# Ending a recurrence: late squares summed by TensorE, one group normalised by GpSimd, and 28 keep-warm matmuls of the routing stage left out

**Profile.** How to read it: one execution, slowest core, us unless ns; L and a number is a source line. 1 busy time by engine, 2 the same in 40 slices (tenths; PEclk the granted TensorE clock), 3 DMA queues, 4 the chain that set the end, 5 groups by cost and what they waited for, 6 DMA issues and landing times. The chain is left out here.

```text
span 1345.3 us, 25879 instructions
## 1 busy us (share of the span) xinstructions
PE 1181.2 (88%) x9691; PEld 928.8 (69%) x9691; DVE 803.7 (60%) x1851; ACT 583.2 (43%) x1472; POOL 521.3 (39%) x568
## 2 busy tenths in 40 slices
PE   6999997798999999988699999995899999779854
PEld 4666666798999999963355656564677777667533
DVE  4666666411122122277899999995676776532886
ACT  3445442121111211155577777772334444334544
POOL 0111111232333333253688888883222121020757
PEclk9999999899999999998799999997999999899975
DMA  4111100788888888379000000002000040037601
GB/s 141 45 48 33 49 13 14 288 330 350 329 320 323 330 318 325 117 200 282 1 0 1 1 1 1 1 1 82 13 10 10 13 193 1 1 130 262 186 5 60
DMA packets 82716, 162.31 MB, mean 121 GB/s; under 512 B 42976, under 2 KB 61536, under 8 KB 76576
## 3 DMA queue, kind: packets, MB, share of 16 engines
q1 hardware_dynamic: 63776, 114.44, 24.9%
q0 software_dynamic: 10224, 44.05, 8.6%
q10 hardware_dynamic: 8592, 2.16, 0.7%
HBM read 134.28 MB, written 26.35 MB: 119 GB/s over the span
## 5 line engine op out<-in xcount | busy, mean ns | idle before, releaser
L936 PE MATMUL banks<-rowsT,w_up 128*128 128x128 f32 x1716 | 199.7, 276 | 0.7 <-DMA w_up<-in_up_w 0.7
L936 PEld LDWEIGHTS banks<-rowsT,w_up 128*128 128x128 f32 x1716 | 196.4, 193 | 1.0 <-DMA w_up<-in_up_w 1.0
L1468 PEld LDWEIGHTS banks<-ys,ident 128*128 128x128 f32 x992 | 126.2, 192 | 95.6 <-POOL ys L1864 64.9
L1860 POOL TENSOR_TENSOR ys<-xT_d,q_by_time 128x1024 f32<-128x1024 f32 x63 | 149.2, 2368 | 37.6 <-ACT xT_d L1598 37.6
L1468 PE MATMUL banks<-ys,ident 128*128 128x64 f32 x992 | 135.0, 291 | 17.5 <-POOL ys L1864 17.4
L1459 PE MATMUL banks<-made,ident 128*128 128x512 f32 x256 | 138.3, 622 | 10.8 <-DVE made L1794 10.8
L1694 ACT ACTIVATE banks<-banks,rate 128x256 f32<-128x256 f32 x256 | 104.0, 444 | 69.3 <-DVE made L1789 69.3
L1107 DVE TENSOR_TENSOR hT<-banks,silu 64x128 f32<-64x128 f32 x39 | 11.0, 283 | 167.6 <-ACT silu L995 167.6
L950 PE MATMUL banks<-w_down,hT 128*128 128x256 f32 x468 | 107.5, 379 | 0.6 <-DVE res L1117 0.6
L1792 DVE TENSOR_REDUCE banks<-made 128x32 f32<-128x544 f32 x128 | 93.1, 728 | 4.4
L878 POOL DMA_DIRECT2D w_down<-in_down_w x39 | 22.4, 574 | 189.3 <-PE banks L950 181.2
(11 more groups left out here) (322 smaller groups left out, 2348.2 us busy)
## 6 DMA issues: line engine op xcount, KB each, us to landing
w_up<-in_up_w SPq DMA_DIRECT2D x39, 1408.0 KB, 5.9
w_down<-in_down_w POOLq DMA_DIRECT2D x39, 768.0 KB, 5.2
inter<-res_x SPq DMA_DIRECT2D x16, 512.0 KB, 3.1
back<-inter SPq DMA_DIRECT2D x15, 512.0 KB, 4.1
patches<-in_patches SPq DMA_DIRECT2D x16, 384.0 KB, 3.3
f<-in_f SPq DMA_DIRECT2D x6, 1024.0 KB, 11.5
ys<-token_rows SPq DMA_DIRECT2D x16, 256.0 KB, 2.9
xn_rows<-xn_all SPq DMA_DIRECT2D x16, 128.0 KB, 1.7
```

Source lines behind the costliest of these rows:

```text
L936: ins = pe.matmul(out[:, m * P:(m + 1) * P], w[:, c, m * P:(m + 1) * P], x[:, c, :], start=(c == 0), stop=(c == 1))
L1468: ins = pe.matmul(o_sum[t % 2], ident[:, :], products[t % 2][:, :, :, n], start=(n == 0), stop=(n == FOLDED - 1))
L1860: pool.tensor_tensor(qs[:, :, :, :], Sc[(t + 1) % 2][:, :, :, :], bcast(qt[:, t, :, :], 2, HD), ALU.mult).then_inc(sem("qs_made"), 1)
```

**Timings so far.**

| what | before |
|---|---|
| median of 3 runs (lowest to highest) | 1346.96 us (1340.47 to 1353.21) |
| the profiled execution's own time | 1346.96 us |
| span of the profile | 1345.3 us |
| mean granted clock of TensorE | 0.958 |
| busy: PE / DVE / ACT / POOL | 1181.2 / 803.7 / 583.2 / 521.3 us |
| keep-warm matmuls in the routing stage | 232.41 to 239.24 us, and 245.90 to 249.42 us |
| first expert tile starts | 249.70 us |
| squares of late tokens on ScalarE, 704 and 128 elements | 0.85 and 0.31 us |
| their sums on VectorE | 1.39 and 0.28 us |
| mean of a chunk out of PSUM (L1606) | 0.35 us |
| store of group 0 issued, first load of it issued | 921.99 us, 924.64 us |
| TensorE's first instruction behind the barrier | 928.03 us |

**Reference program.**

```python
    def _L0_ffn_ref(x, norm_scale, w_router, w_up, w_down):
        ...
        scores = jnp.einsum('bsd,ed->bse', xn, w_router)
        _, ids = jax.lax.top_k(scores, TOP_K)
        ...
        h = val * jax.nn.silu(gate)
        y = jnp.einsum('bseh,edh->bsed', h, w_down)
    ...
    def _L1_attn_ref(...):
        ...
        def step(S, inp):
            qt, kt, vt, at, bt = inp
            Sd = at[..., None, None] * S
            u = vt - jnp.einsum('bhk,bhkv->bhv', kt, Sd)
            Sn = Sd + bt[..., None, None] * kt[..., None] * u[:, :, None, :]
            o = jnp.einsum('bhk,bhkv->bhv', qt, Sn)
            return (Sn, o)
        ...
        o = o * jax.lax.rsqrt(jnp.mean(o * o, -1, keepdims=True) + EPS)
        o = o.reshape(b, n, d) * norm_w
        return o @ Wo
```

**Modification.** The two bursts of keep-warm matmuls in the routing stage go. At the end of the recurrence, tokens 51 to 61 become a fourth chunk, which ScalarE squares as it does the others and TensorE sums with 16 matmuls into PSUM; ScalarE takes its mean out, then squares the last two tokens, whose squares VectorE sums. The early guess now stands behind the fourth chunk's square. GpSimd multiplies group 3 and VectorE groups 0 to 2.

```diff
--- before.py
+++ after.py
@@ -955,7 +955,6 @@
         m = both[:, :, :].rearrange("p t e -> p (t e)")
         pe.matmul(rank_bank, const["before"][:, :], m, start=True, stop=True)
         pe.matmul(total_bank, const["ones"][:, :], m, start=True, stop=True).then_inc(sem("ranks"), 1)
-        keep_warm(pe, banks[:, 7, 0:P], ident[:, :], 18)
         pe.wait_ge(sem("pair_named"), 1)
         pe.wait_ge(sem("lane_named"), 1)
         for i in range(PAIRS):
@@ -965,7 +964,6 @@
                 ins = pe.matmul(NAMES, row_hot[:, i, :], named[:, n, i, :], start=(i == 0 and n == 0),
                                 stop=(i == PAIRS - 1 and n == 1))
         ins.then_inc(sem("names"), 1)
-        keep_warm(pe, banks[:, 7, 0:P], ident[:, :], 10)
         turn_rows(0)
         turn_rows(1)
         up(0)
@@ -1244,9 +1242,9 @@
 
 
 YS = 4
-CUTS = (0, 17, 34, 51)
-IN_STEPS = len(CUTS) - 1
-LASTS = ((CUTS[-1], TOK - 2), (TOK - 2, TOK))
+CUTS = (0, 17, 34, 51, TOK - 2)
+CHUNKS_O = len(CUTS) - 1
+IN_STEPS = CHUNKS_O - 1
 LAST = TOK - CUTS[-1]
 FOLDED = HD // 2
 SUM_PARTS = ((0, 3), (3, 6), (6, 9), (9, 12), (12, 14), (14, HD))
@@ -1309,9 +1307,7 @@
     prod = flat[:, 0:n_prod].rearrange("p (g v k) -> p g v k", g=CG, v=HD)
     outer = by_state(flat[:, n_prod:n_prod + n_outer])
     squares = w[:, :, :].rearrange("p c n -> p (c n)")[:, 0:HD * CG * CUTS[1]].rearrange("p (d n) -> p d n", d=HD)
-    n_last = CG * HD * (TOK - 2 - CUTS[-1])
-    last_squares = [flat[:, n_prod + n_outer + a:n_prod + n_outer + b].rearrange("p (g d t) -> p g d t", g=CG, d=HD)
-                    for a, b in ((0, n_last), (n_last, CG * HD * LAST))]
+    last_squares = flat[:, n_prod + n_outer:n_prod + n_outer + CG * HD * LAST].rearrange("p (g d t) -> p g d t", g=CG, t=LAST)
     products = [by_state(front["ys"][:, 2 * i:2 * i + 2, :, :].rearrange("p n k d -> p (n k d)")) for i in range(2)]
 
     def state(b):
@@ -1321,7 +1317,7 @@
     o_sum = [banks[:, b, 0:CG * HD].rearrange("p (g v) -> p g v", g=CG) for b in (5, 7)]
     u = banks[:, 4, 0:CG * HD].rearrange("p (g v) -> p g v", g=CG)
     halves = [slice(2 * h, 2 * h + 2) for h in range(2)]
-    summed_early, summed_late = slice(0, CUTS[-1]), slice(CUTS[-1], TOK)
+    summed_early, summed_late = slice(0, CUTS[IN_STEPS]), slice(CUTS[IN_STEPS], TOK)
     outs = [chains[n].rearrange("g (b h) (d t) -> g h d b t", h=HEADS, d=HD) for n in "qkv"]
 
     def o_n2(n):
@@ -1540,6 +1536,8 @@
             for n in range(IN_STEPS):
                 if 0 <= t - CUTS[n + 1] - 6 < len(SUM_PARTS):
                     sum_squares(n, t - CUTS[n + 1] - 6)
+        for part in range(len(SUM_PARTS)):
+            sum_squares(IN_STEPS, part)
 
     def scalar(act):
         def norm(t):
@@ -1617,10 +1615,6 @@
                 act.wait_ge(sem("o_summed"), n)
             act.square(chunk_squares(n).rearrange("p d (g t) -> p g d t", g=CG),
                        o[:, :, :, CUTS[n]:CUTS[n + 1]]).then_inc(sem("o_squared"), 1)
-
-        def square_last(n):
-            a, b = LASTS[n]
-            act.square(last_squares[n], o[:, :, :, a:b]).then_inc(sem("last_squared"), 1)
 
         norm(0)
         norm(1)
@@ -1708,12 +1702,13 @@
                 if t == CUTS[n + 1] + 6 + len(SUM_PARTS):
                     mean_out(n)
         store_out(TOK - 3)
+        square_out(IN_STEPS)
         act.wait_ge(sem("on_mean"), IN_STEPS)
         guess(summed_early, 1)
-        act.wait_ge(sem("o_made"), TOK - 2)
-        square_last(0)
+        mean_out(IN_STEPS)
         act.wait_ge(sem("last_o"), 2)
-        square_last(1)
+        act.square(last_squares, o[:, :, :, CUTS[-1]:TOK]).then_inc(sem("last_squared"), 1)
+        act.wait_ge(sem("on_mean"), CHUNKS_O)
         act.wait_ge(sem("on_x"), 1)
         guess(summed_late, 2)
         first_loads(act)
@@ -1805,16 +1800,16 @@
         ins.then_inc(sem("last_o"), 1)
         dve.wait_ge(sem("qs_made"), TOK - 1)
         dve.tensor_reduce(o[:, :, :, last - 1], products[(last - 1) % 2], AX.X, ALU.add).then_inc(sem("last_o"), 1)
-        for n, (a, b) in enumerate(LASTS):
-            dve.wait_ge(sem("last_squared"), n + 1)
-            once.mark(dve.tensor_reduce(n2[:, :, a:b], last_squares[n].rearrange("p g d t -> p g t d"), AX.X, ALU.add))
+        dve.wait_ge(sem("last_squared"), 1)
+        ends = n2[:, :, CUTS[-1]:TOK]
+        once.mark(dve.tensor_reduce(ends, last_squares.rearrange("p g d t -> p g t d"), AX.X, ALU.add))
         once.settle()
-        ends = n2[:, :, summed_late]
         dve.tensor_scalar(ends, ends, 1.0 / HD, 1e-6, ALU.mult, ALU.add).then_inc(sem("on_x"), 1)
         dve.wait_ge(sem("on_guess"), 2)
         newton(n2[:, :, summed_late], rn[:, :, summed_late], tmp[:, :, summed_late])
+        starts_free(dve, sem("rn_late"), 1)
         dve.wait_ge(sem("rn_early"), 1)
-        for g in range(CG):
+        for g in range(CG - 1):
             dve.tensor_tensor(o[:, g, :, :], o[:, g, :, :], bcast(rn[:, g, :], 1, HD), ALU.mult
                               ).then_inc(sem(f"normed_o{g}"), 1)
 
@@ -1872,6 +1867,11 @@
         pool.tensor_scalar(z, z, -0.5, 1.5, ALU.mult, ALU.add).then_inc(sem("rn_parts"), 1)
         pool.wait_ge(sem("rn_parts"), 3)
         pool.tensor_tensor(y, y, z, ALU.mult).then_inc(sem("rn_early"), 1)
+        pool.wait_ge(sem("rn_early"), 1)
+        pool.wait_ge(sem("rn_late"), 1)
+        g = CG - 1
+        pool.tensor_tensor(o[:, g, :, :], o[:, g, :, :], bcast(rn[:, g, :], 1, HD), ALU.mult
+                           ).then_inc(sem(f"normed_o{g}"), 1)
 
     return {"early_loads": early_loads, "sync": sync, "tensor": tensor, "scalar": scalar, "vector": vector,
             "gpsimd": gpsimd}
```

**Outcome.** Slower: a run takes 0.52% more time than it did.

| | before | after |
|---|---|---|
| median of 20 runs (lowest to highest) | 1347.42 us (1337.58 to 1353.70) | 1353.78 us (1343.82 to 1359.89) |
| ratio after to before, 95% interval | | 1.0052 (1.0034 to 1.0072), that is +7.0 us (4.6 to 9.7) |
| the profiled execution's own time, span | 1346.96, 1345.3 us | 1355.69, 1354.0 us |
| mean granted clock of TensorE | 0.958 | 0.947 |

What follows compares the result with a forecast made beforehand. The prediction took waits for row names and gathered rows to bound the expert layer's start, and serial steps the recurrence's end. 0.5 + 3.0 - 0.3 = +3.2 us on 1346.96 gave 1350 us, range 1342 to 1357.

Steps and rivals of the forecast that it cites:

- Keep-warm matmuls: First expert tile: first up projection slows from 5.08 to about 8 us, the wait for weights hides 2.9: +0.5 us.
- Sums by TensorE: End of the recurrence: sixteen slices summed in about 3.9 us, then serial small steps, delay the late guess: +3.0 us.
- Group 3 on GpSimd: Multiplies after the late guess: VectorE's 4.63 us shorten by 1.2, last store and barrier come about 0.3 us earlier.
- The rival that I named: First two or three expert tiles: clock stays at 1.2 GHz, each 5 to 8 us longer, near 1365 us; chance 0.04.

**Why the prediction was right in direction and short in size.**

I forecast +3.2 us, within 1%; measured were +7.0 us (interval 4.6 to 9.7), ratio 1.0052. The forecast sum lies below that interval. The range of 1342 to 1357 us held the median of 1353.78 because it was as wide as the spread of single runs, not because the sum was right. The main cause is the end of the recurrence: from the last copy of outputs to TensorE's first instruction behind the barrier the changed kernel took 17.35 us, against 12.11. With that part of the change alone the kernel was 1.0034 times as long as before (1.0006 to 1.0062); with the 28 keep-warm matmuls left out alone, 1.0000 times (0.9972 to 1.0029).

- **Keep-warm matmuls, forecast +0.5 us.** The mechanism held: without them the first up projection began at 1.2 GHz (granted clock 0.50) and took 5.96 us in the kernel with that part alone and 6.95 in the changed one, instead of 5.08. The 8 us of the forecast were too many, and as added up they left nothing: 8 less 5.08 less the 2.9 hidden. The 0.5 needs the turning of the next rows in between as well (0.41 us). The second projection waited for its weights in either case, and began 26.65 and 26.8 us after the first rank matmul, against 27.0. The term is about zero.
- **Sums by TensorE, forecast +3.0 us.** The late guess started 3.12 us later after the last copy than before. That the small square queues behind the mean held: with the square put ahead of it, the guess came 0.37 us after the sums and not 1.15. The 16 sums were put at 3.9 us and took 4.25, and that they came so near is partly luck. The row that the figure came from, four weight loads in 0.53 us, gives 4.2 by plain proportion. And that row stood at full clock, while the clock fell to half 3.1 us after these sums began: missed was that it can fall while they run. In four other kernels with the same sums it fell 2.7, 2.7, 1.7 and 1.5 us after their begin, and they took 4.59, 4.63, 5.53 and 5.70 us: the earlier it fell, the longer they took. In these kernels the term is 3.5 to 4.4 us by the same count; a kernel's profile shows one execution, so how often each length comes isn't known.
- **Group 3 on GpSimd, forecast -0.3 us. This is the step that failed.** I took the two engines to multiply side by side, 1.2 us off VectorE. The runs showed the opposite: while both worked, VectorE's three multiplies took 5.64 us and GpSimd's one 3.37. With GpSimd held back until VectorE had ended they took 3.50 and 2.34. The middle one of VectorE's three took 3.36 us, and it ended about 1.1 us after GpSimd's. The DMA queue that stores the groups stood behind group 2, so its load of group 0 left 4.8 us after the store of group 0, not 2.7, and the last store and the barrier came later still. From VectorE's first multiply to the barrier it was 9.30 us, against 7.29: +2.0. Undoing this one part in the changed kernel gave 7.40, and doing it alone in the kernel before gave 9.37. The Trainium skill states it as a rule, in "SBUF — State Buffer", section "Who interferes with whom": a VectorE instruction with two SBUF inputs contends with a GpSimd instruction that reads SBUF. By the Trainium skill, "SBUF — State Buffer", section "Summary: rules for kernel authors", the second one to issue "fully blocks" until the first finishes. The trace agrees, with the lengths above: each multiply of both engines reads `o` and `rn` from SBUF.

That VectorE must read both operands from SBUF for this wasn't tried by a run, but the trace of the changed kernel holds a contrast (line, engine, tiles, count, busy us, mean ns of one):

```profile
L1855 POOL TENSOR_TENSOR ys<-xT_d,q_by_time 128x1024 f32<-128x1024 f32 x63 | 149.3, 2369 | 36.7 <-ACT xT_d L1596 36.7
...
L1789 DVE TENSOR_TENSOR made<-kb,banks 128x512 f32<-128x512 f32 x128 | 87.9, 687 | 4.4
L1784 DVE TENSOR_TENSOR made<-banks,ka 128x512 f32<-128x512 f32 x128 | 87.5, 683 | 2.8 <-POOL kb L1827 2.4
```

In the recurrence GpSimd multiplies two operands from SBUF, while VectorE multiplies with one of its operands in PSUM (`banks`). There the two overlap and neither grows: GpSimd's 63 took 2352 to 2383 ns, near the 2.34 us that its multiply of group 3 took alone, and VectorE's took 681 to 692 and 686 to 689.

My sum with the measured terms is 0 + 3.1 + 2.1 = 5.2 us in the profiled execution (the 2.1 with the 0.1 us ahead of the first multiply), and up to 6.65 where the clock fell earlier in the sums (18.76 against 12.11 us for the stretch with the end of the recurrence changed alone); both lie in the interval of 4.6 to 9.7.

One difference between the profiles stays. In the eight profiles the stage behind the barrier took 267 to 269 us in the three kernels that have the keep-warm matmuls (267 before) and 272 to 277 in the five that don't (272 after; 277 with the matmuls left out alone, whose timed ratio is 1.0000). Single profiles mislead here, as the kernel before varies by itself: in 35 timed runs its mean granted clock was 0.946 to 0.964, and its time 1341.89 to 1356.69 us, as a rule the longer the lower the clock. The timed runs bound what is left. On average the clock is about 0.005 lower without the matmuls (0.949 against 0.954), and about 0.003 of it lies in the routing stage itself (0.62 to 0.65 between 228 and 262 us of the profiles, against 0.75 to 0.80), where it was hidden. The other 0.002 would be worth some 1.5 us, an estimate from how time follows the clock in those 35 runs (0.8 us for each 0.001). So an effect of that size may be there, which the interval of the ratio neither shows nor excludes; the 5 to 10 us between single profiles are for the most part not the change's.

The rival that I named, a clock that stays low for two or three expert tiles, did not come: the first tile's up projection began at 253.23 us, and from 258 us on the granted clock was 1.00.

**What to carry to other kernels.**

Moving a piece of work from VectorE to GpSimd doesn't free VectorE where both then work with two operands from SBUF, as here; whether it came to that shows in the longest instruction of a group, not in its mean. Before work goes to an idle engine, ask what the old place did under the wait: here the late guess came 3.51 us after the last copy while ScalarE and VectorE squared and summed all 13 columns, and 6.63 us after it with 11 of them summed by TensorE, whose sums alone took 4.25 us. A lost clock costs only what isn't hidden, here nothing that the runs resolve, as the second tile's weights came later anyway.

**What the runs showed of the hardware that was not expected.**

- TensorE's granted clock can fall while it counts as busy: in the chain of 32 records of 44 columns it went from 1.00 over 0.73 to 0.50 (kernel with the end of the recurrence alone), and the chain took 5.53 us, where the changed kernel had 4.25. It fell within the chain in all five kernels that have it, 1.5 to 3.1 us after its begin; ahead of the chain TensorE had stood idle for about 1.3 us.
- The same kernel's time follows the granted clock: in 35 runs of the kernel before, 1343.85 us at a mean of 0.964 and 1356.69 us at 0.948.
- With GpSimd last at work, the barrier opened 4.33 us after the last store was issued and 4.35 us after GpSimd's last instruction ended, against 2.6 to 2.8 us after the last store in the other kernels, where VectorE multiplied last. Only one kernel showed it, and the cause wasn't tried.
- The span of an instruction that is shut out counts the wait: GpSimd's multiply shows 3.37 us beside VectorE's and 2.34 alone, and VectorE's 3.36 against 1.22. Beside VectorE's instructions with one operand in PSUM, GpSimd's multiply of the same size kept its length (2352 to 2383 ns, 63 of them).
